# Banded attention with queries and keys in one-bank units and score banks given back one by one

**Trace summary.** How to read it: one execution, slowest core, us unless ns; L and a number is a source line. 1 busy time by engine, 2 the same in 40 slices (tenths; PEclk the granted TensorE clock), 3 DMA queues, 4 the chain that set the end, 5 groups by cost and what they waited for, 6 DMA issues and landing times.

```text
span 1686.4 us, 34833 instructions
## 1 busy us (share of the span) xinstructions
PE 1506.8 (89%) x14164; PEld 970.7 (58%) x14164; DVE 1257.7 (75%) x2201; ACT 1189.3 (71%) x2347; POOL 507.8 (30%) x350
## 2 busy tenths in 40 slices
PE   4898988798889998989999999988988899998898
PEld 2666654455556555557666655554446556565575
DVE  5989796657787577797889876887268856776874
ACT  4457645487767777688777867734886678877786
POOL 3534020013343222444343131400034234433550
PEclk9999998899999999999999999987999999999999
DMA  6321252012040012121113125230013000110110
GB/s 215 113 102 63 76 141 40 4 48 53 10 99 17 23 29 62 43 58 39 48 49 64 26 78 130 80 82 9 10 36 69 18 14 14 30 23 10 23 27 20
DMA packets 53583, 88.32 MB, mean 52 GB/s; under 512 B 5840, under 2 KB 27088, under 8 KB 51664
## 3 DMA queue, kind: packets, MB, share of 16 engines
q1 hardware_dynamic: 53424, 86.09, 19.2%
HBM read 55.78 MB, written 15.60 MB: 42 GB/s over the span
## 4 chain that ended last, share of the span: by engine, by line
PE 54%; DVE 29%; ACT 11%; issue 4%; POOL 1%; DMA 1%; SPq 0%; ACTq 0%; DVEq 0%; POOLq 0%
PE psum L614 6%; DVE neg_max L1232 5%; PE psum L708 5%; PE psum L690 4%; PE psum L883 3%; DVE ssq L1267 3%; ACT tiles L1634 3%; DVE tiles L1411 2%; DVE lmax L1277 2%; PE psum L1015 2%; PE psum L1007 2%; PE psum L915 2%; PE psum L1025 2%; PE psum L868 2%; PE psum L835 2%
## 5 line engine op out<-in xcount | busy, mean ns | idle before, releaser
L1795 POOL TENSOR_TENSOR tiles<-tiles 128x1024 f32<-128x1024 f32 x64 | 152.3, 2380 | 350.9 <-DVE tiles L1413 350.9
L614 PE MATMUL psum<-cst,tiles 128*128 128x128 f32 x1440 | 217.1, 285 | 41.2 <-DVE neg_max L1232 8.3
L1785 POOL TENSOR_TENSOR tiles<-cst,b_columns 128x512 f32<-128x512 f32 x128 | 150.9, 1196 | 329.9 <-PE psum L690 231.7
L614 PEld LDWEIGHTS psum<-cst,tiles 128*128 128x128 f32 x1440 | 165.7, 145 | 116.3 <-issue 72.0
L1232 DVE TENSOR_REDUCE neg_max<-psum 128x2 f32<-128x768 f32 (+3 forms) x176 | 188.2, 1117 | 25.1 <-PE psum L835 24.5
L1634 ACT ACTIVATE tiles<-psum,lmax,invn 128x128 f32<-128x128 f32 x512 | 186.0, 476 | 23.2 <-DVE lmax L1282 20.7
L1806 POOL TENSOR_TENSOR tiles<-tiles,lsum 128x1024 f32<-128x1024 f32 x64 | 121.9, 1905 | 174.1 <-DVE lsum L1288 174.0
L1153 DVE TENSOR_TENSOR_SCAN tiles<-tiles,psum 128x512 f32<-128x512 f32 x128 | 150.9, 1203 | 21.7 <-PE psum L690 17.1
L690 PE MATMUL psum<-tiles 128*128 128x128 f32 x1024 | 139.1, 289 | 14.8 <-DVE tiles L1153 6.9
L690 PEld LDWEIGHTS psum<-tiles 128*128 128x128 f32 x1024 | 130.9, 202 | 35.7 <-issue 26.1
L1578 ACT ACTIVATE tiles<-psum 128x768 f32<-128x768 f32 (+1 forms) x128 | 113.7, 920 | 52.2 <-PE psum L835 49.3
(11 more groups left out here) (232 smaller groups left out, 3446.8 us busy)
## 6 DMA issues: line engine op xcount, KB each, us to landing
tiles<-bc_scratch SPq DMA_DIRECT2D x64, 512.0 KB, 3.7
v_prev<-tiles SPq DMA_DIRECT2D x112, 128.0 KB, 2.3
split_scratch<-tiles SPq DMA_DIRECT2D x96, 128.0 KB, 2.4
tiles<-split_scratch SPq DMA_DIRECT2D x32, 384.0 KB
wts<-in_wts SPq DMA_DIRECT2D x1, 3114.0 KB, 15.6
tiles<-in_x SPq DMA_DIRECT2D x8, 256.0 KB, 3.1
out<-tiles SPq DMA_DIRECT2D x8, 256.0 KB, 2.4
tiles<-in_rowp SPq DMA_DIRECT2D x1, 768.0 KB, 7.4
```

Source lines behind the costliest of these rows:

```text
L614: ins = nc.tensor.transpose(ps[:, j * 128:(j + 1) * 128], src[:, j * 128:(j + 1) * 128], ident)
L1785: tt(blocks(T(S6_B[n % 2])), ident.unsqueeze(1).to_broadcast([P, NJ, 128]), own(b_columns)[:, :, n:n + 1].to_broadcast([P, NJ, 128]), ALU. ...
L1795: tt(T(TURNED, 2), T(TURNED, 2), T(TURNED + 2, 2), ALU.add).then_inc(sem("qk_sum"), 1)
```

**Starting point.**

| | value |
|---|---|
| time, median of 3 runs (lowest to highest) | 1690.87 us (1689.91 to 1694.05) |
| span of the profiled execution | 1686.4 us |
| TensorE (PE) busy | 1506.8 us, 89% |
| VectorE (DVE) busy | 1257.7 us, 75% |
| ScalarE (ACT) busy | 1189.3 us, 71% |
| GpSimd (POOL) busy | 507.8 us, 30% |
| loads of function tables on ScalarE | 89, 114.2 us |

**Task.**

```
h = shift_token(x)                       # second half of the channels one token later
q, k, v = split(h @ wqkv, 3)             # 8 heads of 64
q = l2norm(q) * qs;  k = l2norm(k) * ksc
q = q * cos * scale + rotate_half(q) * sin * scale
k = k * cos / scale + rotate_half(k) * sin / scale
...
sim = einsum('bhwid,bhwjd->bhwij', bq * 8.0, bk)     # 64 queries against 128 keys
mask = (i < j) | (i > j + WINDOW) | (j == -1)
attn = softmax(where(mask, -max, sim))
x = x + einsum('bhwij,bhwjd->bhwid', attn, bv) @ wo
h = layernorm(shift_token(x)) * lg + lb
a, g = split(h @ w1 + b1, 2);  x = x + (a * gelu(g)) @ w2 + b2
```

**Modification.**

- The projection of queries and keys becomes two units of one bank each (t = 0 for queries, 1 for keys), and so do the squares and the products with the rotary tables.
- The score unit still takes two banks, but each is given back after its own half of the exponentials; maximum and exponential are split in halves e = 0, 1.
- The product with the sines is taken without exchanging the halves of a head; GpSimd exchanges them in the sum that follows, in two instructions instead of one. The sine tables are signed the other way, and the rolled copies of the scales go.
- The squares lie in the tiles of the turned probabilities (LPT) and no longer in tiles of their own (SQ). So the squares wait for older value products, and the copies of the turned probabilities wait for the next block's sum of squares.
- The network lists the next block's projections ahead of this block's turned probabilities, and the tables ORDER and BANKS are new from end to end.

```diff
...
+        n += projected(l, 0)
-            n += [("PE", "lqk_in", l, j), ("ACT", "qk_sq", l, j), ("DVE", "sum_sq", l, j), ("DVE", "qk_turned", l, j), ("PE", "lv_in", l, j),
-                  ("ACT", "lv", l, j), ("ACT", "inv_norm", l, j), ("POOL", "qk_sum", l, j), ("POOL", "k_rot", l, j), ("PE", "lq_turn", l, j),
-                  ("PE", "lk_turn", l, j), ("ACT", "lqT", l, j), ("ACT", "lkT", l, j), ("PE", "l_scores", l, j), ("DVE", "l_bias", l, j),
-                  ("ACT", "l_exp", l, j), ("DVE", "l_inv", l, j), ("POOL", "l_probs", l, j), ("SP", "v_moved", l, j), ("PE", "lp_turn", l, j, 0),
-                  ("PE", "lp_turn", l, j, 1), ("ACT", "lpT_a", l, j), (LPT_B, "lpT_b", l, j), ("PE", "l_values", l, j), ("ACT", "lo", l, j),
-                  ("PE", "l_out", l, j), ("DVE", "y1", l, j)]
+            n += [("PE", "lq_turn", l, j), ("PE", "lk_turn", l, j), ("ACT", "lqT", l, j), ("ACT", "lkT", l, j)]
+            n += [("PE", "l_scores", l, j)]
+            for e in range(2):
+                n += [("DVE", "l_bias", l, j, e), ("ACT", "l_exp", l, j, e)]
+            n += [("DVE", "l_inv", l, j), ("POOL", "l_probs", l, j)]
+            if j + 1 < NJ:
+                n += projected(l, j + 1)
+            n += [("PE", "lp_turn", l, j, 0), ("PE", "lp_turn", l, j, 1), ("ACT", "lpT_a", l, j), ("ACT", "lpT_b", l, j),
+                  ("PE", "l_values", l, j), ("ACT", "lo", l, j), ("PE", "l_out", l, j), ("DVE", "y1", l, j)]
...
+def projected(l, j):
+    n = []
+    for t in range(2):
+        n += [("PE", "lqk_in", l, j, t), ("ACT", "qk_sq", l, j, t), ("DVE", "qk_turned", l, j, t)]
+    return n + [("DVE", "sum_sq", l, j), ("PE", "lv_in", l, j), ("ACT", "lv", l, j), ("SP", "v_moved", l, j), ("ACT", "inv_norm", l, j),
+                ("POOL", "qk_sum", l, j), ("POOL", "k_rot", l, j)]
 def preparation():
...
 def banks_of(name):
-    return 2 if name in ("scores", "probs_turn", "row_scores", "pair_scores", "lqk_in", "l_scores") else 1
+    return 2 if name in ("scores", "probs_turn", "row_scores", "pair_scores", "l_scores") else 1
 def begins(name, args):
...
-        held.update(dict.fromkeys(both, key))
+        held.update({i: (key, i - first) for i in both})
...
-        Y, HT, LQT, LKT, LV, LP, LPT, TURNED, SQ, LOT = 1, 2, 3, 4, 6, 8, 10, 12, 14, 16
+        Y, HT, LQT, LKT, LV, LP, LPT, TURNED, LOT = 1, 2, 3, 4, 6, 8, 10, 12, 16
...
-                def take(name, *args, freed_by, banks=1):
+                def take(name, *args, freed_by, banks=1, apart=False):
-                    for held in before[key]:
-                        for s, n in freed[held]:
+                    for held, i in before[key]:
+                        for s, n in freed[held][i]:
-                    freed[key] = freed_by
+                    freed[key] = [[w] for w in freed_by] if apart else [freed_by] * banks
                 def place(name, *args):
...
-                def lqk_in(l, j):
+                def lqk_in(l, j, t):
-                    ps = take("lqk_in", l, j, freed_by=[at("qk_sq", l, j), at("qk_turned", l, j)], banks=2)
-                    mm(ps[:, 0:512], lhs, wts[:, a:a + 512], start=True, stop=True)
-                    full(mm(ps[:, 512:1024], lhs, wts[:, a + 512:a + 1024], start=True, stop=True))
+                    a += t * INNER
+                    full(mm(take("lqk_in", l, j, t, freed_by=[at("qk_sq", l, j, t), at("qk_turned", l, j, t)]), lhs, wts[:, a:a + INNER], start=True, stop=True))
                 def lv_in(l, j):
...
-                    ps = take("l_scores", l, j, freed_by=[at("l_exp", l, j)], banks=2)
+                    ps = take("l_scores", l, j, freed_by=[at("l_exp", l, j, 0), at("l_exp", l, j, 1)], banks=2, apart=True)
...
-                                                           ("qsin", "qs_sw", 8.0 * TWO10), ("ksin", "ks_sw", TWO10))):
+                                                           ("qsin", "qs", 8.0 * TWO10), ("ksin", "ks", TWO10))):
...
                 def sum_sq(l, j):
-                    dve.wait_ge(*at("qk_sq", l, j))
+                    dve.wait_ge(*all_of("qk_sq", [(l, j, 0), (l, j, 1)]))
-                    step(nc.vector.tensor_reduce(own(ssq)[:, j % 2, :, :], T(SQ, 2).rearrange("p (t h d) -> p t h d", t=2, d=LDIM),
+                    step(nc.vector.tensor_reduce(own(ssq)[:, j % 2, :, :], T(LPT, 2).rearrange("p (t h d) -> p t h d", t=2, d=LDIM),
-                def l_bias(l, j):
-                    ps = ready2("l_scores", l, j)
-                    b = j % 2
+                def l_bias(l, j, e):
+                    ps = ready2("l_scores", l, j)[:, e * 512:(e + 1) * 512]
-                        dve.wait_ge(*at("l_exp", *back(l, j, 2)))
-                    step(nc.vector.tensor_reduce(own(lmax)[:, b, :], ps.rearrange("p (i n) -> p i n", n=128), AX.X, ALU.max, negate=True))
+                        dve.wait_ge(*at("l_exp", *back(l, j, 2), e))
+                    m = own(lmax)[:, j % 2, 4 * e:4 * e + 4]
+                    step(nc.vector.tensor_reduce(m, ps.rearrange("p (i n) -> p i n", n=128), AX.X, ALU.max, negate=True))
-                    inv_q = own(invn)[:, j, 0, :].rearrange("p (g e) -> p e g", e=2)
-                    m = own(lmax)[:, b, :].rearrange("p (e g) -> p e g", e=2)
-                    tt(m, m, inv_q, ALU.mult).then_inc(sem("l_bias"), 1)
+                    tt(m, m, own(invn)[:, j, 0, e:LHEADS:2], ALU.mult).then_inc(sem("l_bias"), 1)
                 def l_inv(l, j):
-                    dve.wait_ge(*at("l_exp", l, j))
+                    dve.wait_ge(*all_of("l_exp", [(l, j, 0), (l, j, 1)]))
...
-                def qk_turned(l, j):
+                def qk_turned(l, j, t):
-                        dve.wait_ge(*product("lq_turn", *back(l, j, 1)))
-                        dve.wait_ge(*product("lk_turn", *back(l, j, 1)))
-                    ps = ready2("lqk_in", l, j)
-                    dve.wait_ge(*at("qk_sq", l, j))
-                    v = ps.rearrange("p (t h d) -> p t h d", t=2, d=LDIM)
-                    cos = tables[:, l, 0:2, j, :].unsqueeze(2).to_broadcast([P, 2, LHEADS, LDIM])
-                    sin = tables[:, l, 2:4, j, :].unsqueeze(2).to_broadcast([P, 2, LHEADS, LDIM])
-                    t1, t2 = (T(TURNED + 2 * i, 2).rearrange("p (t h d) -> p t h d", t=2, d=LDIM) for i in range(2))
+                        dve.wait_ge(*product(("lq_turn", "lk_turn")[t], *back(l, j, 1)))
+                    ps = ready("lqk_in", l, j, t)
+                    dve.wait_ge(*at("qk_sq", l, j, t))
+                    v = ps.rearrange("p (h d) -> p h d", d=LDIM)
+                    cos, sin = (tables[:, l, 2 * i + t, j, :].unsqueeze(1).to_broadcast([P, LHEADS, LDIM]) for i in range(2))
+                    t1, t2 = (T(TURNED + 2 * i + t).rearrange("p (h d) -> p h d", d=LDIM) for i in range(2))
-                    tt(t2[:, :, :, 0:32], v[:, :, :, 32:64], sin[:, :, :, 0:32], ALU.mult)
-                    tt(t2[:, :, :, 32:64], v[:, :, :, 0:32], sin[:, :, :, 32:64], ALU.mult).then_inc(sem("qk_turned"), 1)
+                    tt(t2, v, sin, ALU.mult).then_inc(sem("qk_turned"), 1)
                 def f_norm(l):
...
-                        act.wait_ge(*at("l_exp", l - 1, j))
+                        act.wait_ge(*all_of("l_exp", [(l - 1, j, 0), (l - 1, j, 1)]))
...
-                def l_exp(l, j):
+                def l_exp(l, j, e):
-                    ps = ready2("l_scores", l, j)
-                    b = j % 2
-                    act.wait_ge(*at("l_bias", l, j))
+                    ps = ready2("l_scores", l, j)[:, e * 512:(e + 1) * 512]
+                    act.wait_ge(*at("l_bias", l, j, e))
-                        act.wait_ge(*product("lp_turn", *back(l, j, 1), 0))
-                        act.wait_ge(*product("lp_turn", *back(l, j, 1), 1))
-                    pr = T(LP, 2)
-                    for e in range(2):
-                        for g in range(4):
-                            i = e * 4 + g
-                            ins = fn(pr[:, i * 128:(i + 1) * 128], ps[:, i * 128:(i + 1) * 128], ACT.Exp,
-                                     bias=own(lmax)[:, b, i:i + 1], scale=own(invn)[:, j, 0, 2 * g + e:2 * g + e + 1])
+                        act.wait_ge(*product("lp_turn", *back(l, j, 1), e))
+                    pr = T(LP + e)
+                    for g in range(4):
+                        ins = fn(pr[:, g * 128:(g + 1) * 128], ps[:, g * 128:(g + 1) * 128], ACT.Exp,
+                                 bias=own(lmax)[:, j % 2, 4 * e + g:4 * e + g + 1], scale=own(invn)[:, j, 0, 2 * g + e:2 * g + e + 1])
                 def lpT_a(l, j):
+                    if j + 1 < NJ:
+                        act.wait_ge(*at("sum_sq", l, j + 1))
...
-                def qk_sq(l, j):
-                    ps = ready2("lqk_in", l, j)
-                    if (l, j) > (0, 0):
-                        act.wait_ge(*at("qk_sum", *back(l, j, 1)))
-                    fn(T(SQ, 2), ps, ACT.Square).then_inc(sem("qk_sq"), 1)
+                def qk_sq(l, j, t):
```

(52 more changed lines are left out.)

249 lines of the change are left out of this document (115 added, 134 removed).

**Predicted.** TensorE was taken to bound the kernel, busy 1506.8 of 1686.4 us. Split price, bank relief and new orders summed as 14 - 8 - 15 = -9 us, giving 1682 us, range 1652 to 1708.

**After the run.** Run time went down by 2.8%.

The changed kernel takes 1643.74 us (1641.92 to 1647.23, 4 runs) against 1690.39 us of the kernel before in the same comparison. The ratio is 0.9721 with a 95% interval of 0.969 to 0.9751, so the change gives 2.8%, or 47 us.

The account below looks back on a forecast made before the run.

Parts of the forecast that it names:

- three terms of the sum: Change in total time: 14 us added by VectorE's extra work, 8 us off for banks, 15 us off for new orders.
- The new orders: Unit orders on the engines: finer units let them pack the remaining 170 us of TensorE idle better, taken as 15 us.
- The price of the split: Extra instructions on the helpers: VectorE gains 40 to 49 us, costing about 14 us at the end, if nothing else moved.
- the second small product: VectorE, score maximum split in halves: its small product of 481 ns is made twice, up to 31 us more.
- The direct relief of the banks: TensorE idle before projections (3.8 us) and score masks (5.6 us): at most 9 us, entered as 8 in the sum.
- a new coupling that could hurt: Probability copies wait for the next block's sum of squares, squares for older value products; in the slower case, near 1705 us.

**Why the prediction was wrong.**

The prediction was 1682 us with a range of 1652 to 1708; the kernel took 1643.74 us. The way was right, at a chance that I had put at 0.50, and the size was not: 9 us were forecast, 47 came. Of the three terms of the sum none came out as sized.

**The main cause.** The gain comes from the new orders of the units on the engines, and these stand on two freedoms that the other parts of the change give: a bank that comes back by itself, and squares that share no tiles with the turned products. The split units with the early give-back of banks took 1690.76 us in the old orders, ratio 0.9998. The new orders took 1703.44 us when the banks were given back in pairs, and 1740.20 us when the squares lay in the tiles of the sine products as before, both with banks chosen anew; with both freedoms and such banks it was 1660.78 us, and with the banks of the changed kernel 1643.74 us. TensorE's idle time fell from 179.6 to 141.9 us. So the change is not a sum of parts: the split with the early give-back was worth nothing without the new orders, and the new orders were worth less than nothing without either freedom. The move of the squares was not run by itself in the old orders.

**The price of the split: forecast 14 us at the end, measured none.** With the split alone, in the old orders and without the early give-back, the kernel took 1690.49 us, ratio 0.9989. VectorE's busy time rose by 8.4 us there, where 40 to 49 us were forecast, GpSimd's by 10.8 and ScalarE's by 3.8 us, where about 10 us each were. Two steps of the price were wrong. A second instruction adds 2 x 681 - 1216 = 146 ns by the records, as forecast, but it starts 82 ns before the record of the first ends, so it takes 64 ns of the engine. And the second small product was taken at its mean of 481 ns; its median was 167 ns in the kernel before and 164 ns in the split one. All 21 long ones of 64 in the kernel before (492 to 1431 ns) started under an instruction of GpSimd and ended 20 to 26 ns after it, so the mean held waiting for GpSimd, not work. That the rest cost nothing at the end fits VectorE's idle quarter of the span, and TensorE's idle time was 178.4 us against 179.6 us.

**The direct relief of the banks: forecast 8 us, measured none by itself.** In the old orders the early give-back changed 1690.49 into 1690.76 us. The likely reason, which no run shows by itself, is that a written order made for banks in pairs has no one standing there to take the half that comes free.

**The new orders: forecast 15 us, less than a tenth of the idle time; measured 47 us, together with banks and squares.** This was the step that failed, the mis-sized term of the sum. That finer units give an order more places was right for these orders; the 15 us was a guess with no row behind it. Engines run a fixed list each, so one late unit holds up whatever is behind it in every batch. The idle time that went was spread: by stage, the banded attention lost 20.8 us of it, but scan and chunk attention 14.0 us, though their units did not change. In the banded attention TensorE idled 49.9 us before and 29.1 us after. Four batches now go through that stage together where at most three did, but so they do with banks in pairs (58.8 us idle there) and with the squares back (84.3 us), so that is not the gain by itself. The bound was the whole idle time of 179.6 us, and the range should have reached much further down.

**The squares in the tiles of the turned probabilities** were counted as a new coupling that could hurt. They were the larger of the two freedoms: 79.4 us when undone alone, with banks by the same rule (1740.20 against 1660.78 us). The squares used to share tiles with the sine products, so the sum of squares had to be done before the turned products could be written. In the new order at least one of the two turned products goes ahead of the sum of squares in 52 of 64 blocks. With the squares back VectorE idled 48.7 us before that sum, against 11.2 us, and hardly longer before sum and turned products together (55.5 against 53.0 us); what grew was GpSimd's wait for the turned products, from 433.5 to 535.1 us, and behind GpSimd the turns on TensorE wait.

**What stays open.** Taking a freedom away from an order that was made for it shows that the order uses it, not that there is no other order. Three orders of my own, from a local search, took 1697.65 us (whole units), 1733.76 us (split units) and 1703.46 us (whole units, started at the new orders), and in all three TensorE stood 30 to 38 us for the transfers that stack the keys, which the search had priced too low. So whether whole units could reach 1644 us in other orders is not settled. The searched orders of whole units left TensorE 16.6 us idle in scan and chunk attention, where it was 34.8 us before and 20.8 us in the changed kernel, so that part of the gain came there without finer units, while the idle time in the 16 heads grew from 51.9 to 96.8 us. With the new orders simply laid on whole units the kernel took 1862.47 us. How much of the 42.7 us for banks given back in pairs is the choice of banks is open too, since the choice alone moved the time by 17 us.

By the Trainium skill, PSUM — Partial Sum Buffer, section "PSUM bank collisions raise a hardware error", two engines may not be on the same bank and the same 32 partitions at once; units of 128 partitions, as here, are therefore guarded bank by bank. No run here shows a collision. That it matters whether a bank is given back by itself is what the runs with 1703.44 us (in pairs) and 1660.78 us (one by one) bear out. The Trainium skill, VectorE: DVE Perf Modes, section "The TRN2 errata — SBUF-src ops pay a fixed extra latency per instruction", speaks of a measured fixed term of about 150 cycles for an instruction of VectorE, which at the 0.96 GHz of that section is 156 ns, an estimate. The 146 ns by which two halves of 681 ns outlast the whole of 1216 ns are near it, though these products read PSUM as well as SBUF; the overlap of the records, 82 ns here, has to be taken off before it is a price.

**What to carry to other kernels.**

Where several streams share engines with fixed lists, a finer unit or an earlier release has to be judged together with the order that uses it: undone alone it may cost more than the whole gain (79.4 us against 47 us here), and added alone it may bring nothing. Look for tiles that two producers share without need, since they fix an order on an engine that nothing in the data asks for. Take the price of a small instruction from its median, look at what ends its long cases, and bound the gain of a new order by all of the bounding engine's idle time, not by that in front of the changed units.

**What the runs showed that was not expected.**

- The choice of PSUM banks alone, with every engine's order the same, moved the time from 1643.74 to 1660.78 us. The idle time before the score masks, which take two neighbouring banks, went from 1.9 to 13.6 us.
- The small products of VectorE (4 elements in each of 128 partitions) lasted 164 ns in the median and up to 1401 ns in the split kernel in the old orders. The 50 of 128 that lasted over 250 ns all started while GpSimd was busy with an instruction and ended 17 to 26 ns after it; in the changed kernel 65 of 128 were as long, and all did so, ending 15 to 29 ns after it. The profile counts this waiting as busy time of VectorE.
- The same 14164 multiplications were busy for 1490.9 to 1558.5 us, most in the kernel with most idle time (301.8 us), whose trace also shows the lowest granted clock, 0.943. The busy time does not follow the mean clock alone: the least of it, 1490.9 us, came at 0.976 and 1499.9 us at 0.981.
